# A compressed interaction network on one core: steps unrolled, layer 0 products moved from GpSimd to VectorE, fewer split tiles, gathers per step

**Trace summary.** One profiled execution on the slowest core, in us unless ns is written; L12 is line 12 of the kernel. 1 busy time (PEld: TensorE's weight loads), 2 busy tenths in 40 slices (PEclk: granted clock), 3 DMA queues, 4 the chain that ended last, 5 costly groups with the idle time before them and its releaser, 6 DMA issues.

```text
span 1628.0 us, 14710 instructions
## 1 busy us (share of the span) xinstructions
PE 1329.4 (82%) x3960; PEld 754.0 (46%) x3960; DVE 1376.0 (85%) x927; ACT 581.2 (36%) x703; POOL 827.9 (51%) x472
## 2 busy tenths in 40 slices
PE   0067797888898898888888898889988897898889
PEld 0033454545455454445544454445544454454446
DVE  3055798999889898899888999889899999989994
ACT  0012433333343343334333343234433433343345
POOL 6616556565556555565466555554566533223340
PEclk9998899999999999899998999899989999999999
DMA  4398857777877776776877778677867767777610
GB/s 93 55 194 167 169 125 157 159 153 149 178 148 166 149 166 132 160 146 133 188 153 154 152 164 159 138 150 155 178 139 148 152 152 154 157 155 154 143 34 1
DMA packets 136664, 235.23 MB, mean 144 GB/s; under 512 B 18018, under 2 KB 25299, under 8 KB 136644
## 3 DMA queue, kind: packets, MB, share of 16 engines
q1 hardware_dynamic: 123364, 227.30, 68.2%
q0 software_dynamic: 11776, 7.69, 2.6%
q10 hardware_dynamic: 1504, 0.01, 0.1%
HBM read 229.83 MB, written 5.12 MB: 144 GB/s over the span
## 4 chain that ended last, share of the span: by engine, by line
POOL 39%; issue 35%; DMA 11%; PE 8%; DVE 3%; SPq 2%; ACT 2%; POOLq 0%; DVEq 0%; ACTq 0%
POOL emb L342 19%; POOL x_shift L358 11%; DMA x_rep<-x_scratch 9%; POOL low L368 8%; PE z_ps L454 4%; PE z_ps L466 2%; DVE prod L766 1%; DVE low L785 1%; ACT high L602 1%; DMA x_pair<-x_scratch 1%; SPq L286 1%; SPq L288 1%; SPq L298 1%; PE z_ps L528 0%; PE z_ps L529 0%
## 5 line engine op out<-in xcount | busy, mean ns | idle before, releaser
L766 DVE TENSOR_TENSOR prod<-x_pair,x_dup 128x2048 f32<-128x2048 f32 (+1 forms) x416 | 733.5, 1788 | 119.3 <-DMA x_pair<-x_scratch 74.6
L602 ACT CAST high<-prod 128x1024 fp32r<-128x1024 f32 x352 | 360.7, 1045 | 763.2 <-DVE prod L766 741.9
L785 DVE TENSOR_TENSOR low<-prod,high 128x1024 fp32r<-128x1024 f32 x282 | 499.0, 1782 | 31.5 <-ACT high L602 30.9
L466 PE MATMUL z_ps<-prod,w 128*128 128x512 f32 x1024 | 482.9, 598 | 7.8 <-DVE prod L766 7.8
L358 POOL TENSOR_TENSOR x_shift<-x_shift,x_rep 117x2048 f32<-117x2048 f32 (+1 forms) x62 | 261.9, 4236 | 357.2 <-DMA x_rep<-x_scratch 356.9
L342 POOL DMA_INDIRECT emb<-tbl,ids_now x312 | 361.5, 1159 | 91.4 <-issue 82.3
L466 PE MATMUL z_ps<-high,w_hi 128*128 128x512 f32 x768 | 378.0, 492 | 12.6 <-DVE high L782 10.5
L454 PE MATMUL z_ps<-x_shift,w 117*128 117x512 f32 (+1 forms) x448 | 260.2, 740 | 130.4 <-POOL x_shift L358 103.1
L368 POOL TENSOR_TENSOR low<-prod,high 128x1024 fp32r<-128x1024 f32 x70 | 190.0, 2716 | 303.0 <-ACT high L602 302.7
L466 PE MATMUL z_ps<-high,w_lo 128*128 128x512 f32 (+1 forms) x768 | 313.5, 408 | 0.0
L466 PE MATMUL z_ps<-low,w_hi 128*128 128x512 f32 x704 | 232.6, 412 | 82.2 <-DVE low L785 43.1
(11 more groups left out here) (57 smaller groups left out, 272.8 us busy)
## 6 DMA issues: line engine op xcount, KB each, us to landing
x_pair<-x_scratch SPq DMA_DIRECT2D x192, 512.0 KB, 6.7
x_shift<-x_scratch SPq DMA_DIRECT2D x64, 546.0 KB
x_pair<-x_scratch SPq DMA_DIRECT2D x32, 1024.0 KB, 7.8
x_pair<-x_scratch SPq DMA_DIRECT2D x32, 896.0 KB, 11.6
x_shift<-x_scratch SPq DMA_DIRECT2D x32, 468.0 KB
x_rep<-x_scratch SPq DMA_DIRECT2D x96, 78.0 KB
emb<-tbl,ids_now POOLq DMA_INDIRECT x312
x_scratch<-x0t POOLq DMA_DIRECT2D x16, 312.0 KB, 7.7
```

What stands on the lines that cost most here:

```text
L466: last = nc.tensor.matmul(z_ps[l][:, :], w, p, start=first[0], stop=(left == 0))
L602: nc.scalar.copy(high[0:n, (sk + k) % HRING, 0:b - a, :], prod[0:n, (sg + g) % RING, 0:b - a, :]).then_inc(s_hi, 1)
L766: nc.vector.tensor_tensor(ring[:, slot * GT:slot * GT + b - a, :], x0_pair[:, parity, a:b, :], x_dup[l][:, :].unsqueeze(1).to_broadcast([S ...
L785: nc.vector.tensor_tensor(low[0:n, slot, 0:b - a, :], prod[0:n, slot, 0:b - a, :], high[0:n, (sk + k) % HRING, 0:b - a, :].bitcast(FP32), ...
```

**Timings so far.**

| measured | value |
| --- | --- |
| median of 3 runs | 1627.45 us (1623.88 to 1640.13) |
| the profiled execution's span | 1628.0 us |
| TensorE busy | 1329.4 us, 82% |
| VectorE busy | 1376.0 us, 85% |
| ScalarE busy | 581.2 us, 36% |
| GpSimd busy | 827.9 us, 51% |
| DMA, mean over the span | 144 GB/s, 235.23 MB |

**Reference program.**

```python
e = stack([tbl_f[ids[:, f]] for f in range(39)], axis=1)      # 1024 x 39 x 16
x0 = xk = e
for idx, (W, b) in enumerate(((w0, b0), (w1, b1), (w2, b2))): # W: 39 x k x 128, k = 39, 64, 64
    z = relu(einsum('bhd,bkd,hks->bsd', x0, xk, W) + b[None, :, None])
    if idx < 2:
        xk, direct_part = z[:, :64], z[:, 64:]
    else:
        direct_part = z
    direct.append(direct_part)
logit = sum(concatenate(direct, axis=1), axis=-1)             # 1024 x 256
h = relu(concatenate([logit, dense_ctx], axis=1) @ W_top1 + b_top1)
y = relu(h @ W_top2 + b_top2) @ W_top3
```

**Patch.** The loops over chunks are unrolled, and all counts are constants. The tables are one array, and a step has 11 gathers of 117 rows (39 fields by three samples) at computed row numbers, whose result SyncE stores to DRAM without transposes; columns are now ordered by sample and then dimension. The weights come in the order of the tiles, so only layer 0 and the split tiles are prepared on the core. The halves of a pair load (rows 0 to 63, and 64 to 127) are issued by SyncE and by ScalarE. Layer 0's products are made by VectorE, tile by tile, from a copy of `x0_rep` that ScalarE writes to PSUM. Each layer splits groups 3 and 7 (four tiles) and the tail half tile; all low parts are VectorE's. Products are made in five parts of four tiles. GpSimd only gathers.

```diff
-SPLIT = {1: (2, 3, 5, 6, 7, TAIL), 2: (0, 2, 4, 5, 6, 7, TAIL)}
-PAIRS = (0, 4, 8, 12, TILES)
+PARTS = 5
+PT = TILES // PARTS
+PG = PT // GT
+TAIL = NG - 1
+SPLIT = (3, 7, TAIL)
+EB = 4
+def jobs_of(k):
+    return ([(2, k - 2)] if k >= 2 else []) + ([(1, k)] if k < STEPS else [])
+    rep_ps = nc.alloc_psum_tensor("rep_ps", [S, N], FP32)
 sync
-            with sp.Fori(1, CHUNKS) as c:
-                chunk(c)
+            for k in range(2, STEPS):
+                if k + 1 < STEPS:
+                    store(k + 1)
+                load_pairs(k, 0)
+                load_pairs(k, 1)
+                if k + 1 < STEPS:
+                    load_shifts(k + 1)
+                for part in range(2, PARTS):
+                    load_pairs(k, part)
+            def load_pairs(i, part):
+                if i >= 2:
+                    sp.wait_ge(s_prod, first_group(2, i - 2) + PG * (part + 1))
+                sp.dma_start(*pair_half(i, part, 0)).then_inc(s_pair[i % 2][part], 16)
 gpsimd
-            def products0(step, part):
...
-                nc.gpsimd.tensor_tensor(x0_shift[:, a:b, :], x0_shift[:, a:b, :],
-                                        x0_rep[:, :].unsqueeze(1).to_broadcast([ROWS0, b - a, N]),
-                                        ALU.mult).then_inc(s_prod0, 1)
+            def gather(i):
+                if i >= EB:
+                    pool.wait_ge(*stored(i - EB))
+                for g in range(GPS):
+                    at = i * GPS + g
+                    pool.indirect_dma_start(emb[:, i % EB, g * D:(g + 1) * D], None, table[:, :],
+                                            bass.IndirectOffsetOnAxis(ap=idx[:, at:at + 1], axis=0)).then_inc(s_emb[i % EB], 16)
+            for i in range(STEPS):
+                gather(i)
 tensor
+            for k in range(2, SLOTS_ALL):
+                if k < STEPS:
+                    layer0(k)
+                layer(2, k - 2)
+                if k < STEPS:
+                    layer(1, k)
 scalar
+            def load_pairs(i, part):
+                if i >= 2:
+                    act.wait_ge(s_prod, first_group(2, i - 2) + PG * (part + 1))
+                act.dma_start(*pair_half(i, part, 1)).then_inc(s_pair[i % 2][part], 16)
+            def rep_to_psum(i):
+                act.wait_ge(s_shift, 2 * SLOTS * 16 * (i + 1))
+                if i > 0:
+                    act.wait_ge(s_prod0, TILES0 * i)
+                nc.scalar.copy(rep_ps[0:ROWS0, :], x0_rep[:, :]).then_inc(s_rep, 1)
+            for k in range(2, SLOTS_ALL):
...
+                for part in range(PARTS):
+                    for g in range(PG * part, PG * (part + 1)):
+                        if g in SPLIT:
+                            round_high(2, k - 2, g)
+                    if k < STEPS:
+                        load_pairs(k, part)
+                        if part == 2:
+                            relu_next(0, k)
...
+                if k <= STEPS:
+                    relu_next(1, k - 1)
+                if k < STEPS:
+                    for part in range(PARTS):
+                        for g in range(PG * part, PG * (part + 1)):
+                            if g in SPLIT:
+                                round_high(1, k, g)
+                        if part == 0 and k + 1 < STEPS:
+                            rep_to_psum(k + 1)
+                        if part == 3:
+                            relu_last(k - 2)
 vector
+            def products0(i):
+                dve.wait_ge(s_rep, i + 1)
+                for t in range(TILES0):
+                    n = rows0(t)
+                    nc.vector.tensor_tensor(x0_shift[0:n, t, :], x0_shift[0:n, t, :], rep_ps[0:n, :],
+                                            ALU.mult).then_inc(s_prod0, 1)
+            def products(l, i, part):
+                g = first_group(l, i) + PG * part
+                if g + PG > RING:
+                    dve.wait_ge(s_used, g + PG - RING)
+                if part == 0:
+                    dve.wait_ge(s_x[l], i + 1)
+                if l == 1:
+                    dve.wait_ge(s_pair[i % 2][part], 32 * (i // 2 + 1))
+                slot = GT * (g % RING)
+                nc.vector.tensor_tensor(ring[:, slot:slot + PT, :], x0_pair[:, i % 2, PT * part:PT * (part + 1), :],
+                                        x_dup[l][:, :].unsqueeze(1).to_broadcast([S, PT, N]),
+                                        ALU.mult).then_inc(s_prod, PG)
+            for k in range(SLOTS_ALL):
+                for l, i in jobs_of(k):
...
+                    for part in range(PARTS):
+                        products(l, i, part)
+                        if behind is not None:
+                            low_parts(*behind)
+                        behind = (l, i, part)
+                        if l == 2 and part == 1:
+                            sum01(i)
+                        if l == 1 and part == 2 and 1 <= i < STEPS - 1:
+                            products0(i + 1)
+                        if part == PARTS - 1 and (l == 1 and i >= 2):
+                            sum2(i - 2)
```

More of the change, by code:

```diff
@@ L36 @@
 HALF = S // 2
[L37 to L40, removed]
+SB = 32
 N = SB * D
-STEPS = CHUNKS * QS
+STEPS = B // SB
 SHIFTS = (F + 1) // 2
@@ L81, with rows0, first_group, split_number @@
 MN = 512
[L84 to L105, removed]
+CHUNK = 128
+CHUNKS = B // CHUNK
+def rows0(t):
+    return LAST0 if t == TILES0 - 1 else ROWS0
+SLOTS_ALL = STEPS + 2
+def jobs_of(k):
+    return ([(2, k - 2)] if k >= 2 else []) + ([(1, k)] if k < STEPS else [])
+JOB = {job: n for n, job in enumerate(job for k in range(SLOTS_ALL) for job in jobs_of(k))}
+def first_group(layer, step):
+    return NG * JOB[(layer, step)]
+def split_number(layer, step, g):
+    return NS * JOB[(layer, step)] + SPLIT.index(g)
+def group_of_split(n):
+    return NG * (n // NS) + SPLIT[n % NS]
+def build(nc, dense, ids, base, table, w0a, w0b, wp, ws, wtail, biases, wt1, bt1, wt2, bt2, wt3, ident, out):
     def sb(name, shape, dt=FP32):
@@ L131, in build @@
     high = sb("high", [S, HRING, GT, N], FP32R)
[L132 to L136, removed]
+    w_0 = sb("w_0", [ROWS0, TILES0, S])
+    w_p = sb("w_p", [S, 2, NP, S])
+    w_hi = sb("w_hi", [S, 2, NSP, S], FP32R)
+    w_lo = sb("w_lo", [S, 2, NSP, S], FP32R)
+    wt_hi = sb("wt_hi", [S, 2, S], FP32R)
+    wt_lo = sb("wt_lo", [HALF, 2, S], FP32R)
     bias = sb("bias", [S, 3])
@@ L206, in build, with emb_ready, stored, pair_half @@
     s_out = sem("y_stored")
[L207 to L252, removed]
+    STORES = 2 * SLOTS
+    def emb_ready(step):
+        return s_emb[step % EB], 16 * GPS * (step // EB + 1)
+    def stored(step):
+        return s_scr[step % EB], 16 * STORES * (step // EB + 1)
+    def pair_half(i, part, j):
+        t0, t1 = PT * part, PT * (part + 1)
+        tiles = len(range(2 * t0 + j, min(2 * t1, F), 2))
+        at = x0_dram[i, 2 * t0 + j, :]
+        return (x0_pair[j * HALF:(j + 1) * HALF, i % 2, t0:t0 + tiles, :],
+                bass.AP(at.tensor, at.offset, [[0, HALF], [2 * N, tiles], [1, N]]))
     block = nc.Block()
@@ L258, in _ @@
         def _(sp):
[L259 to L277, removed]
@@ new lines, in _, with store @@
+            for l in range(2):
+                sp.dma_start(w_p[:, l, :, :], wp[l]).then_inc(s_wp, 16)
+            def store(i):
+                sp.wait_ge(*emb_ready(i))
+                for j in range(SLOTS):
+                    cols = GPS * D if j < SLOTS - 1 else (SB - GPS * (SLOTS - 1)) * D
+                    at = slice(j * GPS * D, j * GPS * D + cols)
+                    sp.dma_start(x0_dram[i, 0:F, at], emb[j * F:(j + 1) * F, i % EB, 0:cols]).then_inc(s_scr[i % EB], 16)
+                    sp.dma_start(x0_dram[i, F:ROWS_X, at],
+                                 emb[j * F:j * F + ROWS_X - F, i % EB, 0:cols]).then_inc(s_scr[i % EB], 16)
@@ L288, in load_shifts @@
                     sp.dma_start(x0_rep[j * F:(j + 1) * F, :], x0_dram[i, 0:F, :]).then_inc(s_shift, 16)
[L290 to L294, removed]
-                    for j in range(2):
-                        tiles = len(range(2 * t0 + j, min(2 * t1, F), 2))
-                        at = row(i, 2 * t0 + j)
-                        sp.dma_start(x0_pair[j * HALF:(j + 1) * HALF, parity, t0:t0 + tiles, :],
-                                     bass.AP(at.tensor, at.offset, [[0, HALF], [2 * N, tiles], [1, N]])
-                                     ).then_inc(s_pair[parity][part], 16)
[L302 to L308, removed]
-                    load_shifts(i)
-                    load_pairs(i, q % 2)
-            sp.wait_ge(s_xz, 1)
-            chunk(0)
-            with sp.Fori(1, CHUNKS) as c:
-                chunk(c)
+            def load_pairs(i, part):
+                if i >= 2:
+                    sp.wait_ge(s_prod, first_group(2, i - 2) + PG * (part + 1))
+                sp.dma_start(*pair_half(i, part, 0)).then_inc(s_pair[i % 2][part], 16)
+            store(0)
+            load_shifts(0)
```

(221 more changed lines are left out.)

414 lines of the change are left out of this document (99 added, 315 removed).

**Predicted.** TensorE and the loads were taken to bound each step together at 41.5 us, VectorE waiting; 32 x 41.5 + 97 outside the steps = 1425 us, between 1360 and 1500 us.

**Outcome.** Slower: a run takes 6.5% more time than it did.

The changed kernel took 1737.9 us (median of 4 runs, 1731.4 to 1740.0) against 1629.7 us before (median of 4 runs): a ratio of 1.065, 95% interval 1.060 to 1.071. It is slower by 6.5%, where 1425 us had been forecast. The profiled execution has a span of 1735.8 us.

The account below looks back on a forecast made before the run.

Parts of the forecast that it names:

- VectorE's work: VectorE, per step: products, low parts, tail parts, sums and seven layer 0 products at 0.6 us each make 35 us.
- TensorE's price: TensorE, per step: dearer with 30 plain tiles (26.4 us), eight split ones, two tails and layer 0: 39 to 42 us.
- The bytes: Loads, per step: bytes unchanged, 154 GB/s at a DMA share of 0.76; 35 us with the engines full.
- The gap between the bursts: Loads, per step: some 5 us gap, as next loads start only when layer 2 has used a part; 40 to 41 us.
- The clock: TensorE, layer 0 per step: 6.2 us at the plain tiles' speed, 9.4 us where the clock had fallen.
- The rival that was named: ScalarE issues its half of pair loads late, VectorE waits each step (13.47 us): 1650 us; chance of slower 0.03.
- The work outside the steps: Outside the 32 steps: 137 us before, about 97 us after, with 11 gathers before the first store and no transposes.

**Why the prediction was wrong.**

The main cause of the slower time is where SyncE issues the next step's shift loads; the list of changes doesn't name it, only the diff shows it. A step's pairs come in parts (four before, five now), each loaded as soon as VectorE has used what stood in its place. Before, a step's shifts stood ahead of its own pair loads, and so behind all parts of the step before; the change puts them between the second and third part of the step before. Putting this order alone into the old kernel took it from 1628.0 to 1804.7 us, and taking it out of the changed kernel (shifts behind all five parts, with the layer 0 products and the copy for them moved behind) took that from 1737.9 to 1385.6 us. Moving the layer 0 products alone gave 1683.8 us.

- **VectorE's work: right.** The forecast was that it has 35 us to do in a step. The trace after shows 212 us in 6.24 steps, 34 us. A low part takes 1.22 us in the mean of the changed kernel, against 1.78 on the page before, now that GpSimd does no tensor work. The Trainium skill says in "SBUF — State Buffer", section "SBUF: two separate sides", that VectorE and GpSimd share a pair of ports, which a VectorE operation with two SBUF inputs or a GpSimd operation holds for the whole instruction while the other is blocked. These two means fit that; no row shows which engine held the ports.
- **TensorE's price: right, and for the changed kernel without weight.** The forecast was 39 to 42 us a step. In the kernel with the shifts behind the pairs, TensorE is busy for 260.00 of 260 us, and a step takes 38.9 us (669 of VectorE's instructions, 25 a step, in 130 to 1170 us); with pairs loaded for the first two steps only it is busy throughout as well (1385.1 us). In the changed kernel itself, leaving out nearly half of the plain products changed the time by only 1%.
- **The bytes: nearly right.** The forecast was that the loads of a step need 35 us with the engines full. In the changed kernel the engines work for 38 us of a step. With the shifts behind the pairs the same loads fit into a step of 38.9 us at a DMA share of 0.86, which is 33 us.
- **The gap between the bursts: this step failed.** The loads of a step run in one burst. To it the forecast added "some 5 us" in which no load can run, since the next pairs start only when layer 2 has used a part, and came to 41 us a step; it measured 51. The gap is 12 us, 7 of the 10 us that were missed; the other 3 are the 38 us of loads. The 5 us had no working behind them: the order in which the loads are issued was not followed. VectorE needs the third part early in layer 1, but 1.8 MB of shifts, which nobody needs until the next step's layer 0, stood ahead of it: the part came 35.4 us after the first issue, when nearly all loads were done, and VectorE had waited 15.7 us. Behind it stood 16.0 us of VectorE's work up to the next release, with 3 us of loads left to cover it. The burst and that work ran one after the other, 35.4 + 16.0 = 51.4 us. With the shifts behind the pairs they run in that stretch: the DMA engines are nearly idle for some 6 us of a step, about the gap that was forecast, and VectorE waits 1.4 us in 260 for pairs. So the forecast fits the order that the kernel before had, not the one that the change brought.
- **The clock: a consequence.** TensorE waited with VectorE, and its granted clock was 0.90 in the mean; it stood at 1.00 in the kernel where TensorE worked without waits, with the same matmuls. With nearly half of the plain products left out TensorE waited more and the clock was 0.79, but the kernel was no slower.
- **The rival that was named: only in part.** It had ScalarE's half of the pair loads issued late and VectorE waiting some 13 us a step for it, 1650 us. Such a wait came (15.7 us), but not from ScalarE: between 450 and 770 us its loads of the first four parts landed 11.5 us after their issue in the median, against 23.2 us for SyncE's. With both halves in SyncE's queue the kernel took 1682.5 us, so the second queue costs some 55 us; that it does so by sharing the DMA engines with loads that are needed later is the likely reading, not shown by itself.
- **The work outside the steps: right by its own sum, but not a fixed amount.** The forecast was 97 us; at 51.0 us a step (the mean of 130 to 1410 us), 1735.8 - 32 x 51.0 leaves 104 us. In the kernel with the shifts behind the pairs, at 38.9 us a step, it leaves some 140 us. That this kernel's 1385.6 us lies near the forecast of 1425 us is therefore partly luck: its step is shorter than the forecast's 41.5 us, and the rest is longer.

Two ways in which the shifts delay the third part aren't told apart in the changed kernel: their bytes ahead of it, and SyncE's wait for layer 0 in TensorE before it can issue them (22.8 us in 6 waits, 3.8 each, in a window of 320 us). In the old kernel with the order put in, SyncE shows no such wait in a window of 320 us, and VectorE still waits 81.5 us for pairs there, so that wait isn't needed for the loss. Why, with both halves in SyncE's queue, it still took 33.2 us from the first issue to the third part is open.

**What to carry to other kernels.**

Loads that refill a buffer as it is used form a cycle: release, transfer, use, next release. Follow in it not only the bytes but the order in which they are issued, and put what is needed last behind what is needed first; here that one order, with the copy to PSUM that had to move along, was worth 298 us of 1684 in the changed kernel, at equal bytes. If DMA share and engine shares are all below 0.9, look at one step: an engine full for three quarters of it and idle for the rest shows two stretches that follow each other and could overlap.

**What the runs showed of the hardware.**

With the shifts behind the pairs the DMA engines moved 186 GB/s over 260 us, beside a TensorE that shows no idle time, against 143 GB/s in the changed kernel, so a DMA share of 0.74 was no limit of theirs.

Where a burst ends in the changed kernel, the DMA engines are at 8 tenths for some 9 us and the rate falls to some 160 GB/s (132 to 180). The Trainium skill says in "DMA: Bandwidth & Descriptors", section "Why a DMA increments its semaphore by 16 and not by 1", that a transfer is split over the largest number of engines, up to 16, that divides the outer dimension of both its sides. A shift load has 39 rows on both, so by this rule, as an estimate, it runs on 13 of 16 engines, or 0.81. The trace agrees with the 8 tenths, but doesn't show single engines, and no run here tries shift loads of another shape.
